# Layer norm of each unit with its tokens on the partitions, in a six-layer local-attention kernel on eight cores

## The chip, the cores and the metric

The kernel runs on all 8 cores of one Trainium2 chip. Each core computes two of the sixteen sequences on its own and exchanges nothing with the others. The metric is the device time of the slowest core in microseconds (us); smaller is better. TensorE is written PE, VectorE DVE, ScalarE ACT, GpSimd POOL; SP is the engine that issues most DMAs.

## The reference, cut to what matters

A pre-norm block with one small causal attention comes first, then six layers, each a local attention (window 32, 16 heads of 64) and a gated feed-forward layer. The feed-forward layer holds the layer norm that is changed:

```
def ffn_layer(x, g, bln, W1, b1, W2, b2):
    mu = x.mean(-1, keepdims=True)
    var = ((x - mu) ** 2).mean(-1, keepdims=True)
    xn = (x - mu) / jnp.sqrt(var + 1e-05) * g + bln
    hg = xn @ W1 + b1
    a, gate = jnp.split(hg, 2, -1)
    return a * jax.nn.gelu(gate, approximate=False) @ W2 + b2
...
for i in range(DEPTH):
    x = attn_layer(shift_tokens(x), Wqkv[i], ...) + x
    x = ffn_layer(shift_tokens(x), ln_g[i], ln_b[i], ...) + x
```

The sixteen sequences are 256 tokens of 128 features, everything in fp32.

## The kernel before, in words

A core's work is cut into **units** of 128 tokens: 2 sequences x 2 tiles x 6 layers = 24 units. A unit's attention runs in two halves of eight heads, here called n0 and n1 (n = 2u and 2u + 1). Residual and feed-forward inputs lie with the features on the partitions (X, Y: 128 features x tokens), queries and keys with the tokens on the partitions.

A unit goes through: projection of queries, keys and values of each half (three matmuls each, with weights and rows split in a high and a low part: w_hi, w_lo, xs_hi, xs_lo); squares (ACT) and their sums (DVE, `norms`); rotation by cosine and sine tables (DVE, `rotate_cos`, `rotate_sin`); an inverse root of the sums, nine small DVE steps in a chain (`root`); POOL adds the two parts of the rotation and multiplies by the root (`add`, `norm`); PE transposes, ACT copies out, scores; softmax (DVE `softmax_top`, `softmax_centre`, ACT `exponents`, DVE `softmax_total`, POOL `scale`); transposes, attention, output projection; Y = projection + X (DVE `add_attention`); layer norm; `hidden` (w1), gelu (ACT), gate (DVE), `ffn_out` (w2); X = result + Y (DVE `add_ffn`); the next layer's unit u + 4 reads that X.

The layer norm before has the features on the partitions throughout: PE multiplies by the centring matrix (`centred_rows`, L458), ACT squares (L1009), PE sums the squares over the partitions by a matmul with a column of 1/128 (L463), DVE takes the result out of PSUM (`variance`, L740) into a seventeenth column beside the sixteen head sums of half n1 of unit u + 2, so that the root chain of that half yields its inverse root too. PE spreads the root over 128 columns (`root_rows`, L469), ACT copies it out (L1014), DVE multiplies (`normalise`, L778) and adds the bias (`add_bias`, L787).

There is no scheduler at run time. Each engine has a list written out by hand at the end of its block: `for i in range(UNITS + ...)`, with `at(i, lag)` giving the unit that stands `lag` turns behind. Engines run their lists in order, and semaphores (`wait`) hold them back. All cross-engine order follows from these lists. Ahead of the lists stands a prologue: the loads (SP, and the weights `raw` by ACT), the first layer norm, causal attention and second layer norm of both sequences (`means`, `deviations`, `normed`), and the split of the first layer's weights (ACT w_hi, POOL w_lo). At the end `finish` transposes the last four units back and adds them to the input.

Of the kernel before, what the change touches and what calls it, by code (L numbers as in the profile page):

```python
# [19 lines left out]
ALU = mybir.AluOpType  # L20
# [38 lines left out]
def constants():  # L59
# [4 lines left out]
    c["mean"] = np.full((128, 1), 1.0 / D, np.float32)  # L64
# [58 lines left out]
def build(nc, a, out):  # L123
    with ExitStack() as ctx:
# [42 lines left out]
        f_r = sb("f_r", [128, TILE])  # L167
# [6 lines left out]
        mean = sb("mean", [128, 1])  # L174
# [18 lines left out]
        for r, room in enumerate(rooms):  # L193
# [9 lines left out]
        names = """x_load id_load cload causal_load mload wload wo_load ffn_load qks_load out_done  # L203
# [6 lines left out]
            wo_done y_done xc_done fsq_ready var_done rb_done r_copied fn_mul fn_ready  # L210
# [29 lines left out]
        def _(sp):  # L240
# [5 lines left out]
            sp.dma_start(wmask_f, a["wmask"]).then_inc(W.mload, 16)  # L246
# [14 lines left out]
            load_qks(0)  # L261
            sp.dma_start(vecs[:], a["vecs"]).then_inc(W.mload, 16)
            sp.dma_start(centre[:], a["centre"]).then_inc(W.mload, 16)
            sp.dma_start(mean[:], a["mean"]).then_inc(W.mload, 16)
# [32 lines left out]
        def _(pe):  # L297
# [46 lines left out]
            pe.wait_ge(W.mload, 16 * 4)  # L344
# [108 lines left out]
            def centred_rows(u):  # L453

                _, b, t = where(u)
                wait(pe, W.y_done, 2 * u + 2)
                wait(pe, W.fn_ready, u)
                mm(p_f[:, 128:256], centre[:], shifted(Y, b, t), start=True, stop=True).then_inc(W.xc_done, 1)  # L458

            def variance(u):  # L460

                wait(pe, W.fsq_ready, u + 1)
                mm(p_f[:, 0:1], f_sq[:], mean[:], start=True, stop=True).then_inc(W.var_done, 1)  # L463

            def root_rows(u):

                wait(pe, root_step[1], ROOT * (u + 3))
                r = root_y[:, 1, 2 * HPC:2 * HPC + 1]
                mm(p_f[:, 256:384], r.to_broadcast([128, 128]), ident[:], start=True, stop=True).then_inc(W.rb_done, 1)  # L469
# [47 lines left out]
            for i in range(UNITS + 14):  # L517
                for u in at(i, 5):
                    hidden(u, 0)
                for u in at(i, 3):  # L520
                    transposes(CPU * u + 1, 1)
                for u in at(i, 5):
                    hidden(u, 2)
                for u in at(i, 4):
                    out_projection(u, 0)
                for u in at(i, 3):
                    scores(CPU * u + 1)
                for u in at(i, 5):
                    hidden(u, 1)
                for u in at(i, 2):  # L530
                    project_high(CPU * u + 1, 0)
                    project_low(CPU * u + 1, 0)
                for u in at(i, 3):
                    probs_transposed(CPU * u)
                for u in at(i, 2):
                    project_high(CPU * u + 1, 1)
                for u in at(i, 4):
                    out_projection(u, 1)
                for u in at(i, 5):
                    ffn_out(u)  # L540
                for u in at(i, 2):
                    project_low(CPU * u + 1, 1)
                    transposes(CPU * u, 1)
                for u in at(i, 4):
                    centred_rows(u)
                for u in at(i, 3):
                    attend(CPU * u)
                for u in at(i, 2):
                    transposes(CPU * u, 0)
                for u in at(i, 4):  # L550
                    variance(u)
                for u in at(i, 2):
                    project_high(CPU * u, 2)
                    project_low(CPU * u, 2)
                for u in at(i, 1):
                    project_high(CPU * u, 0)
# [647 lines left out]
```

## Time and profile before

| | |
|---|---|
| median of 3 runs (lowest, highest) | 518.5 us (517.05, 550.99) |
| the profiled execution's own time | 516.13 us |
| its span, slowest core (all cores 510.5 to 514.2) | 514.2 us |
| busy PE, DVE | 453.5 us (88%), 447.5 us (87%) |
| busy ACT, POOL | 398.0 us (77%), 329.6 us (64%) |

The span runs from the first to the last instruction of a core; the device time is 1.93 us longer. A busy PE is not PE at its peak, as matmuls overlap and their ends are modelled. The timeline gives the start and duration of each instruction. On DVE the durations of neighbours overlap by some 0.08 us, so the cost of an instruction is read from its start to the start of the next. The execution at 550.99 us is a disturbed one, and nothing is read from it.

### The profile page before, as it was taken

To read this page: it belongs to the slowest core of one execution; us is meant where nothing else is said; L and a number is where in the kernel's file an instruction comes from. 1 tells how busy PE (TensorE), PEld (TensorE's weight loads), DVE (VectorE), ACT (ScalarE), POOL (GpSimd) and SP (SyncE) were. 2 spreads that over 40 slices of the span, in tenths; PEclk is the share of its full clock that TensorE was granted. 3 is DMA by queue.
4 is the path that set the end of the run, shared out by engine and by line. 5 is a ranking of instruction groups with operands and counts; after the bars stand their busy time and mean duration, and the time that the engine had idled before them with its cause. 6 is when DMAs were issued, how large, how long until landed. Compare 5 with 4: busy or idle time off the path is not lost. (4 is left out here: it accounts for less than half of the span.)

```text
span 514.2 us, 14578 instructions; the slowest of 8 cores (510.5 to 514.2 us)
## 1 busy us (share of the span) xinstructions
PE 453.5 (88%) x5144; PEld 372.0 (72%) x5144; DVE 447.5 (87%) x1264; ACT 398.0 (77%) x766; POOL 329.6 (64%) x298
## 2 busy tenths in 40 slices
PE   0544778999999999999999999999999999999965
PEld 0232557878888887888878888788888878887754
DVE  0578897999999999999999999999999999999652
ACT  1443655988989988998979899889989888889740
POOL 5143776867768677786858778677786766566200
PEclk9965769999999999999999999999999999999995
DMA  7303101107100126110053011071101120110100
GB/s 242 108 1 122 43 0 44 33 22 225 45 26 19 32 60 197 35 45 17 17 151 138 2 44 32 22 220 50 42 1 34 55 86 19 42 32 2 43 2 20
DMA packets 19891, 30.47 MB, mean 59 GB/s; under 512 B 2286, under 2 KB 12524, under 8 KB 19052
## 3 DMA queue, kind: packets, MB, share of 16 engines
q1 hardware_dynamic: 19676, 27.97, 17.6%
q10 hardware_dynamic: 144, 1.57, 0.9%
q8 instruction: 42, 0.69, 0.6%
q14 instruction: 29, 0.24, 0.1%
HBM read 18.26 MB, written 0.26 MB: 36 GB/s over the span
## 5 line engine op out<-in xcount | busy, mean ns | idle before, releaser
L1127 POOL TENSOR_TENSOR rotated<-rotated,root_y 128x512 f32<-128x512 f32 x96 | 99.2, 1044 | 95.1 <-DVE root_y L604 91.6
L1115 POOL TENSOR_TENSOR rotated<-rotated,turned 128x512 f32<-128x512 f32 x96 | 122.7, 1279 | 24.0 <-DVE rotated L690 19.4
L959 ACT ACTIVATE squares<-bank 128x512 f32<-128x512 f32 x96 | 54.6, 595 | 43.5 <-PE bank L372 43.5
L365 PE MATMUL bank<-w_lo,xs_hi 128*128 128x512 f32 x144 | 70.1, 487 | 13.3 <-DVE turned L702 9.5
L702 DVE TENSOR_TENSOR turned<-bank,tab 128x512 f32<-128x512 f32 x96 | 65.9, 686 | 1.8 <-ACT squares L959 1.1
L707 DVE TENSOR_REDUCE ssq<-squares 128x8 f32<-128x512 f32 x96 | 63.0, 679 | 2.5 <-ACT squares L959 2.5
L690 DVE TENSOR_TENSOR rotated<-bank,tab 128x512 f32<-128x512 f32 x96 | 63.5, 682 | 1.1 <-ACT squares L959 0.4
L387 PE MATMUL bank<-ident,rotated 128*128 128x128 f32 x384 | 61.9, 286 | 1.4 <-POOL rotated L1127 1.3
L436 PE MATMUL bank<-pt,vring 128*64 128x64 f32 x1536 | 58.3, 228 | 4.9 <-ACT X L891 1.5
L436 PEld LDWEIGHTS bank<-pt,vring 128*64 128x64 f32 x1536 | 51.7, 139 | 12.4 <-ACT pt L891 7.8
L366 PE MATMUL bank<-w_hi,xs_hi 128*128 128x512 f32 x144 | 59.3, 412 | 0.0
L891 ACT ACTIVATE qbd<-bank 64x512 f32<-64x512 f32 x96 | 56.7, 591 | 3.1 <-PE bank L387 1.9
L1096 POOL TENSOR_TENSOR w_lo<-raw,w_hi 128x512 fp32r<-128x512 f32 x36 | 46.0, 1297 | 19.8 <-ACT w_hi L891 19.8
L891 ACT ACTIVATE pt<-bank 64x512 f32<-64x512 f32 x96 | 56.3, 587 | 2.2 <-PE bank L418 1.0
L1119 POOL TENSOR_TENSOR probs<-probs,total 128x512 f32<-128x512 f32 x48 | 50.2, 1045 | 11.8 <-DVE total L763 11.3
L406 PEld LDWEIGHTS bank<-k_t,qbd 128*64 128x64 f32 x1536 | 48.7, 138 | 12.0 <-issue 12.0
L372 PE MATMUL bank<-w_hi,xs_lo 128*128 128x512 f32 x144 | 56.5, 420 | 0.0
L406 PE MATMUL bank<-k_t,qbd 128*64 128x64 f32 (+1 forms) x1536 | 55.3, 225 | 0.0
L448 PE MATMUL bank<-ot,wo 128*128 128x128 f32 x384 | 50.6, 275 | 0.0
L387 PEld LDWEIGHTS bank<-ident,rotated 128*128 128x128 f32 x384 | 44.4, 144 | 8.0 <-POOL rotated L1127 3.1
L448 PEld LDWEIGHTS bank<-ot,wo 128*128 128x128 f32 x384 | 48.3, 191 | 2.0
L365 PEld LDWEIGHTS bank<-w_lo,xs_hi 128*128 128x128 f32 x144 | 28.7, 199 | 28.8 <-DVE turned L702 25.2
(115 smaller groups left out, 910.9 us busy)
## 6 DMA issues: line engine op xcount, KB each, us to landing
vring<-vring SPq DMA_DIRECT2D x48, 192.0 KB, 2.5
raw<-in_wqkv SPq DMA_DIRECT2D x5, 1536.0 KB, 9.7
wo<-in_wo SPq DMA_DIRECT2D x6, 512.0 KB, 5.5
w<-in_w SPq DMA_DIRECT2D x6, 341.0 KB
raw<-in_wqkv ACTq DMA_DIRECT2D x1, 1536.0 KB, 9.5
vring<-vring SPq DMA_DIRECT2D x24, 64.0 KB, 2.2
qks<-in_qks SPq DMA_DIRECT2D x6, 128.0 KB, 2.5
w<-in_w SPq DMA_DIRECT2D x6, 128.0 KB
```

The costliest lines, as they stand in the source:

```text
L365: mm(dst[:], xh, w_lo[:, buf, cols], start=True, stop=False)
L366: mm(dst[:], xh, w_hi[:, buf, cols], start=False, stop=False)
L387: ins = transpose(bank[:, 128 * hp:128 * hp + 128], rotated[:, n % 2, s, 128 * hp:128 * hp + 128], ident[:])
L406: ins = mm(p_s[64 * p:64 * p + 64, at + skip:at + 2 * WIN], qbd[:, n % 2, hp, w, :, :].rearrange("p e t -> p (e t)"), k_t[:, slot, hp, WIN ...
L436: ins = mm(o[:, :, j, :], vring[:, n % RING_V, j, 128 * hp + DH * k:128 * hp + DH * k + DH], pt[:, n % 2, 2 * quad + j, p, :, WIN * k:WIN ...
L448: ins = mm(p_f[:, 0:TILE], wo[:, layer % 2, PAIRS * hh + k, :], ot[:, (CPU * u + hh) % RING_V, k, :], start=(hh == 0 and k == 0), stop=(hh ...
L690: v.tensor_tensor(rotated[:, n % 2, s, :].rearrange("p (h d) -> p h d", h=HPC), src, cos, ALU.mult).then_inc((W.rot_q, W.rot_k)[s], 1)
L702: v.tensor_tensor(turned[:, n % 2, s, :].rearrange("p (h x f) -> p h x f", h=HPC, x=2), swapped, sin, ALU.mult).then_inc((W.rot_q, W.rot_k ...
L707: v.tensor_reduce(ssq[:, n % 2, HPC * s:HPC * s + HPC], squares[:, n % 2, s, :].rearrange("p (h d) -> p h d", h=HPC), AX.X, ALU.add).then_ ...
L891: return A(dst, src, ACT.Copy)
L1115: gp.tensor_tensor(x, x, turned[:, n % 2, s, :], ALU.add).then_inc((W.add_q, W.add_k)[s], 1)
L1127: gp.tensor_tensor(x, x, root_y[:, n % 2, HPC * s:HPC * s + HPC].unsqueeze(2).to_broadcast([128, HPC, DH]), ALU.mult).then_inc((W.norm_q, ...
```

## The change: what it does

Five things change.

- **The layer norm turns.** `centred_rows` swaps the two operands of the centring matmul, so its result has the tokens on the partitions. ACT squares it and sums each row by its accumulator into f_var. `variance` on DVE reads f_var (SBUF) in place of PSUM. ACT then scales the centred rows by the root, one number per partition (`scaled_rows`), PE transposes once (`rows_back`), and one DVE instruction multiplies by g and adds the bias (`normalise`). The variance matmul, the matmul that spreads the root, the constant `mean` and `add_bias` go.
- **The lists of PE, DVE, ACT and POOL are written in another order** with other lags.
- **The first loads are reordered.** ACT issues the load of `raw` only when x has landed; the mask is loaded after `qks` and has a semaphore of its own; `mean` is not loaded.
- **POOL's early work waits.** Its last two memsets wait for the first layer norm; its weight splits wait in three steps, for the row maxima of the causal attention and for the two halves of the second layer norm.
- **`finish`** stands one turn behind `ffn_out` on PE (lag 9 against 8), where before it stood six turns behind (11 against 5).

```
-        mm(p_f[:, 128:256], centre[:], shifted(Y, b, t), ...).then_inc(W.xc_done, 1)
-    def variance(u):                                   # PE
-        wait(pe, W.fsq_ready, u + 1)
-        mm(p_f[:, 0:1], f_sq[:], mean[:], ...).then_inc(W.var_done, 1)
-    def root_rows(u):
-        wait(pe, root_step[1], ROOT * (u + 3))
-        mm(p_f[:, 256:384], r.to_broadcast([128, 128]), ident[:], ...).then_inc(W.rb_done, 1)
+        mm(p_f[:, 128:256], shifted(Y, b, t), centre[:], ...).then_inc(W.xc_done, 1)
+    def rows_back(u):
+        wait(pe, W.xn_ready, u + 1)
+        transpose(p_f[:, 256:384], f_x[:], ident[:]).then_inc(W.xn_back, 1)
...
     def variance(u):                                   # DVE
-        wait(dve, W.var_done, u + 1)
-        v.tensor_scalar(ssq[:, 1, 16:17], p_f[:, 0:1], LN_EPS, ROOT_SCALE, ALU.add, ALU.mult)
+        wait(dve, W.fsq_ready, u + 1)
+        v.tensor_scalar(ssq[:, 1, 16:17], f_var[:, u % 2, :], ROOT_SCALE / D, ROOT_SCALE * LN_EPS, ...)
...
-        v.scalar_tensor_tensor(p_f[:, 128:256], p_f[:, 128:256], vecs[.., V_G], f_r[:], ALU.mult, ALU.mult)
-    def add_bias(u):
-        v.tensor_scalar(f_n[:], p_f[:, 128:256], vecs[.., V_B], None, ALU.add)
+        v.tensor_scalar(f_n[:], p_f[:, 256:384], vecs[.., V_G], vecs[.., V_B], ALU.mult, ALU.add)
...
     def ffn_squares(u):                                # ACT
-        A(f_sq[:], p_f[:, 128:256], ACT.Square)
+        A(f_sq[:], p_f[:, 128:256], ACT.Square, accum_out=f_var[:, u % 2, :])
-    def root_out(u):
-        copy(f_r[:], p_f[:, 256:384])
+    def scaled_rows(u):
+        wait(act, root_step[1], ROOT * (u + 3))
+        A(f_x[:], p_f[:, 128:256], ACT.Copy, scale=root_y[:, 1, 16:17])
...
+    act.wait_ge(W.x_load, 16)                          # ACT, first instruction
     act.dma_start(raw[:], a["wqkv"][0])
...
+    pool.wait_ge(W.a_normed, B)                        # POOL, ahead of two memsets
+    pool.wait_ge(W.a_max, B)                           # ahead of w_lo splits 0, 1
+    pool.wait_ge(W.y_normed, 1)                        # ahead of 2, 3
+    pool.wait_ge(W.y_normed, 2)                        # ahead of 4, 5
```

The new DVE list, one turn (half n0 is `CPU * u`, half n1 `CPU * u + 1`; the number is the lag):

```
root(n0,5,6) root(n0,6,7) root(n0,7,9) 5 | softmax_centre(n1) 6 | gate(2) 8 | add_attention 7 | add_ffn 8
rotate_cos(n1,q) rotate_sin(n1,q) 5 | softmax_total(n1) 6 | rotate_sin(n1,k) 5 | variance 7
rotate_cos(n1,k) norms(n1,k) norms(n1,q) root(n1,0,5) 5 | split_later_rows 4 | root(n1,5,9) 5
softmax_top(n0) 5 | finish 8 (last four units) | softmax_centre(n0) 5 | norms(n0,q) rotate_cos(n0,k) 4
normalise 7 | softmax_total(n0) 5 | rotate_sin(n0,k) rotate_sin(n0,q) norms(n0,k) rotate_cos(n0,q) 4
softmax_top(n1) 5 | gate(0) 7 | root(n0,0,1) 4 | gate(1) 7 | root(n0,1,2) root(n0,2,5) 4
```

**First place: DVE at the end of the layer norm, in the middle of the program.** `f_n` is the normalised input of `hidden`. Before:

```order
L707 TENSOR_REDUCE ssq<-squares 128x8
L747 TENSOR_REDUCE top<-bank 128x8
L778 SCALAR_TENSOR_TENSOR bank<-bank,vecs,f_r 128x128
L787 TENSOR_SCALAR f_n<-bank,vecs 128x128
L707 TENSOR_REDUCE ssq<-squares 128x8
L754 TENSOR_TENSOR probs<-bank,top 128x512
L724 TENSOR_SCALAR ssq<-ssq 128x16
```

Now:

```order
L737 TENSOR_REDUCE top<-bank 128x8
L744 TENSOR_TENSOR probs<-bank,top 128x512
L697 TENSOR_REDUCE ssq<-squares 128x8
L680 TENSOR_TENSOR rotated<-bank,tab 128x512
L770 TENSOR_SCALAR f_n<-bank,vecs 128x128
L750 TENSOR_REDUCE total<-probs 128x8
L753 RECIPROCAL total<-total 128x8
```

Two instructions have become one (L770), and the reduction of the scores to their maxima now stands directly ahead of the subtraction that reads them.

**Second place: DVE at the root chain of half n0** (`root_y`, `root_t` and `ssq` 16 columns wide), in the middle of the program. Before, other work stood between its steps:

```order
L593 TENSOR_SCALAR root_y<-ssq 128x16
L702 TENSOR_TENSOR turned<-bank,tab 128x512
L747 TENSOR_REDUCE top<-bank 128x8
L595 TENSOR_TENSOR root_t<-root_y 128x16
L597 SCALAR_TENSOR_TENSOR root_t<-root_t,ssq 128x16
L599 SCALAR_TENSOR_TENSOR root_y<-root_t,root_y 128x16
L595 TENSOR_TENSOR root_t<-root_y 128x16
L794 SCALAR_TENSOR_TENSOR hid<-bank,vecs,hid 128x128
L601 TENSOR_TENSOR root_t<-root_t,ssq 128x16
L603 SCALAR_TENSOR_TENSOR root_t<-root_t 128x16
L604 SCALAR_TENSOR_TENSOR root_y<-root_t,root_y 128x16
```

Now:

```order
L777 SCALAR_TENSOR_TENSOR hid<-bank,vecs,hid 128x128
L714 TENSOR_SCALAR ssq<-ssq 128x16
L777 SCALAR_TENSOR_TENSOR hid<-bank,vecs,hid 128x128
L583 TENSOR_SCALAR root_y<-ssq 128x16
L585 TENSOR_TENSOR root_t<-root_y 128x16
L587 SCALAR_TENSOR_TENSOR root_t<-root_t,ssq 128x16
L589 SCALAR_TENSOR_TENSOR root_y<-root_t,root_y 128x16
L585 TENSOR_TENSOR root_t<-root_y 128x16
L591 TENSOR_TENSOR root_t<-root_t,ssq 128x16
L593 SCALAR_TENSOR_TENSOR root_t<-root_t 128x16
L594 SCALAR_TENSOR_TENSOR root_y<-root_t,root_y 128x16
L744 TENSOR_TENSOR probs<-bank,top 128x512
```

The eight steps after the first now follow one another with nothing between.

**Third place: DVE around `variance`, and what POOL does at that time.** DVE now, in the rotation of half n1:

```order
L680 TENSOR_TENSOR rotated<-bank,tab 128x512
L692 TENSOR_TENSOR turned<-bank,tab 128x512
L750 TENSOR_REDUCE total<-probs 128x8
L753 RECIPROCAL total<-total 128x8
L692 TENSOR_TENSOR turned<-bank,tab 128x512
L730 TENSOR_SCALAR ssq<-f_var 128x1
L680 TENSOR_TENSOR rotated<-bank,tab 128x512
L697 TENSOR_REDUCE ssq<-squares 128x8 x2
L714 TENSOR_SCALAR ssq<-ssq 128x16
```

POOL now, from the root of half n0 on (L1121 multiplies by the root, L1109 adds the parts of the rotation, L1113 scales the probabilities):

```order
L1121 TENSOR_TENSOR rotated<-rotated,root_y 128x512
L1109 TENSOR_TENSOR rotated<-rotated,turned 128x512
L1121 TENSOR_TENSOR rotated<-rotated,root_y 128x512
L1109 TENSOR_TENSOR rotated<-rotated,turned 128x512
L1113 TENSOR_TENSOR probs<-probs,total 128x512
L1109 TENSOR_TENSOR rotated<-rotated,turned 128x512
L1121 TENSOR_TENSOR rotated<-rotated,root_y 128x512 x2
```

`variance` stood behind two sums of squares and directly ahead of its root chain before (L740, then L724); now it stands ahead of a rotation, while POOL's chain of four multiplications and additions and its scaling follow the root of n0.

## Rows read from the trace of the kernel before

**Rows 1.** Page, first line: span and instructions.
```profile
span 514.2 us, 14578 instructions; the slowest of 8 cores (510.5 to 514.2 us)
```

**Rows 2.** Busy time and count of each engine in one stretch, clock, DMA share, GB/s.
```profile
200.00:300.00 100.00, 98.03 (x1190) 81.59 (x1191) 95.70 (x271) 89.72 (x172) 74.45 (x67) 1.00 0.21 65
```

**Rows 3.** Waits from 100 to 460 us: total, times, longest.
```profile
PEld bank L365 <- DVE turned L702: 17.8, 40, 0.6
...
DVE f_n L787 <- DVE bank L778: 0.2, 1, 0.2
```

**Rows 4.** DVE timeline, four marks: start, duration, line, form.
```profile
44.75 1.27 DVE L707 TENSOR_REDUCE ssq<-squares 128x8 f32<-128x512 f32 x2
...
83.05 0.43 DVE L724 TENSOR_SCALAR ssq<-ssq 128x16 f32<-128x16 f32 x1
...
463.06 0.17 DVE L724 TENSOR_SCALAR ssq<-ssq 128x16 f32<-128x16 f32 x1
...
477.76 0.18 DVE L604 SCALAR_TENSOR_TENSOR root_y<-root_t,root_y 128x17 f32<-128x17 f32 x1
```

**Rows 5.** DVE timeline of one unit in the middle.
```profile
320.33 0.67 DVE L760 TENSOR_REDUCE total<-probs 128x8 f32<-128x512 f32 x1
321.04 0.20 DVE L763 RECIPROCAL total<-total 128x8 f32<-128x8 f32 x1
...
322.69 0.17 DVE L597 SCALAR_TENSOR_TENSOR root_t<-root_t,ssq 128x16 f32<-128x16 f32 x1
...
323.11 0.18 DVE L595 TENSOR_TENSOR root_t<-root_y 128x16 f32<-128x16 f32 x1
323.20 0.34 DVE L794 SCALAR_TENSOR_TENSOR hid<-bank,vecs,hid 128x128 f32<-128x128 f32 x1
...
334.49 0.35 DVE L778 SCALAR_TENSOR_TENSOR bank<-bank,vecs,f_r 128x128 f32<-128x128 f32 x1
334.88 0.35 DVE L787 TENSOR_SCALAR f_n<-bank,vecs 128x128 f32<-128x128 f32 x1
335.14 0.67 DVE L707 TENSOR_REDUCE ssq<-squares 128x8 f32<-128x512 f32 x1
335.74 0.68 DVE L754 TENSOR_TENSOR probs<-bank,top 128x512 f32<-128x512 f32 x1
336.33 0.58 DVE L724 TENSOR_SCALAR ssq<-ssq 128x16 f32<-128x16 f32 x1
```

**Rows 6.** POOL timeline beside it.
```profile
324.12 1.04 POOL L1127 TENSOR_TENSOR rotated<-rotated,root_y 128x512 f32<-128x512 f32 x1 [1.76 <-DVE root_y L604]
...
328.78 1.05 POOL L1119 TENSOR_TENSOR probs<-probs,total 128x512 f32<-128x512 f32 x1
...
335.47 1.41 POOL L1106 TENSOR_TENSOR tab<-rot,qks 128x256 f32<-128x256 f32 x2
```

**Rows 7.** Timeline of the prologue, DVE and POOL.
```profile
12.16 0.42 DVE L586 TENSOR_REDUCE vring<-x_tok 128x2 f32<-128x256 f32 x1 [12.16 <-DMA x_tok<-in_x]
...
40.90 2.50 POOL L1096 TENSOR_TENSOR w_lo<-raw,w_hi 128x512 fp32r<-128x512 f32 x2 [10.00 <-ACT w_hi L891]
40.94 1.26 DVE L597 SCALAR_TENSOR_TENSOR vring<-vring 128x2 f32<-128x2 f32 x1
```

**Rows 8.** DMA issues: count, KB each, median us from issue to landing.
```profile
raw<-in_wqkv SPq DMA_DIRECT2D x5, 1536.0 KB, 9.7
wo<-in_wo SPq DMA_DIRECT2D x6, 512.0 KB, 5.5
...
out<-x_tok SPq DMA_DIRECT2D x4, 64.0 KB, 1.6
```

**Rows 9.** Chain that ended last, two PE pieces of the last unit's layer norm: start, us.
```profile
498.39 0.40 PE bank L463 x2
...
500.92 0.51 PE bank L469 x2
```

**Rows 10.** DVE timeline, last of the four final additions.
```profile
511.93 0.29 DVE L818 TENSOR_TENSOR x_tok<-x_tok,bank 128x128 f32<-128x128 f32 x1 [0.90 <-PE bank L515]
```

More of the change, by code:

```diff
@@ L540, in _ @@
                     ffn_out(u)
[L541 to L554, printed above, removed]
@@ new lines, in _ @@
+                for u in at(i, 5):
+                    rotate_cos(CPU * u + 1, 0)
+                    rotate_sin(CPU * u + 1, 0)
+                for u in at(i, 6):
+                    softmax_total(CPU * u + 1)
+                for u in at(i, 5):
+                    rotate_sin(CPU * u + 1, 1)
+                for u in at(i, 7):
+                    variance(u)
+                for u in at(i, 5):
+                    rotate_cos(CPU * u + 1, 1)
+                    norms(CPU * u + 1, 1)
+                    norms(CPU * u + 1, 0)
@@ new lines, in _ @@
+                for u in at(i, 5, 2):
+                    root(CPU * u + 1, 0, 5)
+                for u in at(i, 4):
+                    split_later_rows(u)
+                for u in at(i, 5, 2):
+                    root(CPU * u + 1, 5, ROOT)
+                for u in at(i, 5):
+                    softmax_top(CPU * u)
+                for u in last_units(i, 8):
+                    finish(u)
+                for u in at(i, 5):
+                    softmax_centre(CPU * u)
+                for u in at(i, 4):
+                    norms(CPU * u, 0)
+                    rotate_cos(CPU * u, 1)
@@ new lines, in _ @@
+                for u in at(i, 7):
+                    normalise(u)
+                for u in at(i, 5):
+                    softmax_total(CPU * u)
+                for u in at(i, 4):
+                    rotate_sin(CPU * u, 1)
+                    rotate_sin(CPU * u, 0)
+                    norms(CPU * u, 1)
+                    rotate_cos(CPU * u, 0)
+                for u in at(i, 5):
+                    softmax_top(CPU * u + 1)
+                for u in at(i, 7):
+                    gate(u, 0)
@@ L873, in _ @@
[L873 to L883 removed]
+                    root(CPU * u, 1, 2)
+                    root(CPU * u, 2, 5)
@@ L1159, in _ @@
                     norm(CPU * u + 1, 1)
+                for u in at(i, 38):
+                    split_next_weights(u)
+                for u in at(i, 34):
+                    later_tables(u)
+                for u in at(i, 37):
+                    scale(CPU * u)
+                for u in at(i, 36):
+                    add(CPU * u, 1)
+                    norm(CPU * u, 1)
+                    add(CPU * u, 0)
 _INS = {"x": "L0_attn_x", "wqkv": "L0_ffn_Wqkv", "wo": "L0_ffn_Wo", "w1": "L0_ffn_W1", "w2": "L0_ffn_W2"}
```

299 lines of the change are left out of this document (127 added, 172 removed).

## The prediction

> **What bounds the kernel now.** I read the busy times by stretch first, then the waits, then the timelines. In the middle DVE is busy 95.7 of 100 us and PE 98.0 [rows 2], and the waits say which one leads: from 100 to 460 us DVE waits for others 0.2 us in all, while PE's weight loads wait 17.8 us for DVE's rotations [rows 3]. So DVE works without a pause and the rest follows it. A unit's period T is therefore the sum of DVE's steps, and POOL matters only where it stops DVE.
>
> Four marks on DVE cut the span [rows 4]: the loop's first reduction (44.75), the third unit's first root step (83.05), the last unit's (463.06), the end of the last half-n1 root (477.76 + 0.18). So 514.2 [rows 1] = 44.75 prologue + 38.3 filling + 21 x 18.10 + 14.9 + 36.3 tail. I price the change against these five pieces of the profiled execution (516.13 us; 1.93 us outside the span; 2.4 us under the median of the three runs, 518.5).
>
> **Prologue.** DVE stands until 12.16 us for x, 256 KB [rows 7], loaded beside the 1.5 MB of raw that ACT issues at the same moment. With raw held back until x is there, x should land as such a transfer does later: 64 KB take 1.6 us, 512 KB 5.5 us [rows 8], by size 3.3 us for 256 KB. Issued at 0.74 us in the timeline, it lands near 4.1 us instead of 12.16: -8.1. The ends are -5.9 (as slow as the 512 KB) and 0. Raw, 1.5 MB, takes 9.7 us later on [rows 8] and then lands near 14; its first use on ACT stands behind the projections of the first attention, so I price it as hidden. The mask stands two places later on SP's queue and is read by DVE at about that point too. If either is late the first attention waits: 0 to +2, inside the range. The other transfers move up or go, and nothing waits for them early.
>
> Next, POOL stops DVE here. A root step that takes 0.17 us in the loop [rows 5] took 1.26 us and ended at 42.20, as the first of POOL's two weight splits did (half of 2.50 us from 40.90); the step behind it stood likewise until the second split's end at 43.40 [rows 7]. Two steps took 2.46 us instead of two times 0.21: -2.0, since POOL now waits for that layer norm. The splits of chunks 2 and 3 land instead on the short operations just ahead (0 to +1.2), and other early splits leave earlier ones alone (0 to -1.5); I keep -2.0 for all of it. The loop starts at 44.75 - 8.1 - 2.0 = 34.7.
>
> **Filling.** In the new list the first root of a unit stands behind six 512-column operations, where it stood behind two reductions; at 0.60 each (335.14 to 335.74 [rows 5]) the mark is 2.3 us later in the turn: 40.6. It is not lost: what lies between this mark and the end of the n1 root shrinks. I count there eight 512-column operations (4.8 and 0.1), seventeen root steps (3.6) and nine short ones (2.5): 11.0 instead of 14.9.
>
> **The period.** DVE's list against the old one, from starts to starts [rows 5]:
> - two instructions become one: 334.49 to 334.88 goes, -0.39;
> - n0's root chain loses what stood between its steps. A step followed by its reader costs 0.21 (322.69 to 323.11 are two), followed by other work 0.09 (323.11 to 323.20): two places, +0.21 net of the first;
> - the xs_lo subtraction moves into n1's chain: -0.12;
> - maxima directly ahead of their reader: a reduction then costs 0.71 (320.33 to 321.04) instead of 0.60, +0.11; a reciprocal ahead of a rotation +0.12;
> - the first step of n0's root (L724). At 336.33 it took 0.58 us and ended at 336.91, as POOL's table work did (335.47 + 1.41 [rows 6]); unhindered it took 0.17 (463.06 [rows 4]), its start-to-start then 0.07. In the old order it often meets POOL (0.43 and 0.58 us in [rows 4, 5]) and costs about 0.4; in the new one POOL's addition for this half ends about when it starts: -0.3, with +0.15 back where a weight split precedes;
> - the first step of n1's root now comes as POOL ends its second addition: +0.2.
>
> Sum: -0.39 + 0.21 - 0.12 + 0.23 - 0.15 + 0.2 = 0.0, T = 18.1; with half of the small additions hidden, 18.0, which I take. So the saved DVE work pays for the tighter order. Bounds 17.7 (no collisions) and 18.4 (scores that arrive 0.3 us late for their maxima: POOL's chain after n0's root, then PE's transposes, attention, values, projections and scores in a row, come out within 0.2 us of DVE). 21 T = 378.
>
> PE saves the variance matmul and most of `root_rows`, about 0.5 us a unit. That is worth nothing in the middle, since PE waits for DVE; without that cover it would show as 0.5 a unit. ACT's added accumulator read lies in ACT's idle tenth [rows 2]; without it, +0.2 a unit.
>
> **Tail.** From the end of the n1 root all is one chain. Three of the four final additions (0.29 + 0.90 waiting for PE [rows 10], 1.19 each, one after the other) move under the last units: -3.6. The last two units' norms run in the open: the variance matmul (0.40) and the spreading one (0.51) [rows 9] and the second DVE instruction (0.39) go, an accumulator read and one transpose come (0.2 + 0.28): -0.85 each, -1.7. 36.3 becomes 31.0 (29 to 34).
>
> **Sum:** 34.7 + 40.6 + 378 + 11.0 + 31.0 = 495.3, with 1.93 497.2 against 516.13. Held against the median instead it is 499.6; I forecast 499 us.
>
> **Rival 1: POOL stops the turned variance.** It now reads and writes SBUF, as L724 does, which waits for POOL's end; from PSUM (L740) it did not have to. It comes 5.1 us after n0's last root step starts: 0.09, five 512-column operations (3.1), a reciprocal (0.24) and five short ones (1.65). POOL's scaling starts 0.25 + 4.66 = 4.9 us after that step (324.12 to 328.78) and holds 1.05 [rows 6], so the variance would end near 6.0 instead of 5.25: +0.7 in each unit. 0.1 comes back from the late scores: 22 x 0.6 = +13, 512 us. For it: the same kind of instruction at L724. Against: it has one element per partition, not sixteen, and no row shows such a one beside a busy POOL. Nearest by operation is L724, nearest by width L740; I take no stop as the likelier, by a little. The Trainium skill (VectorE: DVE Perf Modes, Mode 2×_2P) lets a one-source fp32 operation in SBUF use both ports when its outer count is even, or odd and equal on both sides, and its page SBUF — State Buffer (Who interferes with whom) says such an operation and a GpSimd one exclude each other for the whole instruction. [...] L724's row agrees with the exclusion (0.58 us against 0.17); no row here shows a count of one.
>
> **Rival 2, slower: POOL's addition lands inside n0's root chain.** POOL follows n1's root with two multiplications, two splits, a scaling and an addition, 7.2 us; DVE reaches n0's chain 7.1 us after it. If POOL is 1.2 us later than I lay it, each unit's chain stands for that addition (1.28), on top of rival 1: T = 18.0 + 0.6 + 1.2 = 19.8, 21 x 1.8 = +38, 537 us. It decides from a stop of some 0.8 us on (T over 19.4: 499 + 21 x 1.4 = 528). Against: the 7.2 and 7.1 move together, and nine units carry no split.
>
> **Rival 3: x lands no sooner,** since SP's other loads fill the rings as raw did: +8, 507 us. Against: x is first in its queue.
>
> **How the numbers follow.** Forecast 0.53, rival 1 0.35, rival 2 0.06, rival 3 0.06. The forecast's own range is 490 to 506. To hold 8 in 10 the range must take in most of rival 1 (508 to 516): 490 to 514. Faster by over 2% (under 508.1 us; 2% is about what a measurement of this kernel can tell from no change): the forecast, rival 3 mostly, and the lower fifth of rival 1: 0.62. Within 2%: 0.32. Slower: 0.06.
>
> **What would show each step.** DVE's first reduction of x at 4 to 5 us, not 12; no root step over 1 us in the second prologue norm; the loop's first reduction near 35 us; one `f_n` instruction of 0.35 us and still no DVE waits in the middle; the distance of two variance steps 18.0 us; the variance at 0.15 us (forecast) or about 0.9 (rival 1); three final additions ahead of the last unit's. A period over 18.4, or waits of DVE for scores, would make the prediction wrong.

## The result, and the profile after

The changed kernel takes **493.52 us** (median of 4 runs, 493.43 to 494.23) against 518.02 us (4 runs) for the kernel before: ratio 0.9536, 95% interval 0.9516 to 0.9556. 499 us was forecast. The ratio, and the medians and ratios of the experiments, leave out runs in which a whole die ran at a lower clock, such as the one of 550.99 us among those before, without which their median is 517.54 us.

The profiled execution took 494.23 us. The page of it, its first line, its busy times and the granted TensorE clock in 40 slices:

```profile
span 492.3 us, 14388 instructions; the slowest of 8 cores (488.2 to 492.3 us)
...
PE 439.9 (89%) x5025; PEld 361.6 (73%) x5072; DVE 434.7 (88%) x1240; ACT 401.9 (82%) x790; POOL 327.7 (67%) x298
...
PEclk9999899999999999999999999999999999999988
```

Outside the span lie 1.93 us, as before. The four marks of [rows 4], now on DVE's timeline of after (start, duration, line, form):

```profile
35.43 0.69 DVE L697 TENSOR_REDUCE ssq<-squares 128x8 f32<-128x512 f32 x1
...
72.68 0.28 DVE L714 TENSOR_SCALAR ssq<-ssq 128x16 f32<-128x16 f32 x1
...
448.56 0.17 DVE L714 TENSOR_SCALAR ssq<-ssq 128x16 f32<-128x16 f32 x1
...
459.17 0.18 DVE L594 SCALAR_TENSOR_TENSOR root_y<-root_t,root_y 128x17 f32<-128x17 f32 x1
```

They cut the span into the forecast's five pieces (us):

| piece | before | forecast | after | after less forecast |
|---|---|---|---|---|
| prologue, to the loop's first reduction | 44.75 | 34.7 | 35.43 | +0.7 |
| filling, to the third unit's root | 38.3 | 40.6 | 37.25 | -3.35 |
| 21 units | 380.0 (18.10 each) | 378.0 (18.0) | 375.88 (17.90) | -2.1 |
| on to the last n1 root's end | 14.9 | 11.0 | 10.8 | -0.2 |
| tail | 36.3 | 31.0 | 32.95 | +1.95 |
| span | 514.2 | 495.3 | 492.3 | -3.0 |

In the middle [rows 2] has become this (same columns: PE, PEld, DVE, ACT, POOL, clock, DMA share, GB/s):

```profile
200.00:300.00 100.00, 96.10 (x1170) 79.98 (x1180) 94.70 (x269) 91.36 (x177) 75.39 (x68) 1.00 0.18 57
```

DVE does not appear among the waits of 100 to 460 us (0.2 us before [rows 3]). PE's main ones there have changed: the weight loads that waited 17.8 us for DVE's rotations [rows 3] now wait for POOL's multiplied rotations and for f_n (total, times, longest):

```profile
PEld bank L385 <- POOL rotated L1121: 12.0, 20, 0.6
...
PEld bank L480 <- DVE f_n L770: 6.9, 20, 0.4
```

### The profile page after: what moved, and what is told of

It is laid out like the page before. It is cut to its first block, busy times and chain, and to the rows that moved or that the text cites. A ratio compares the mean times of both kernels' runs of the same rounds, so it can differ in the third digit from the quotient of the medians.

```text
span 492.3 us, 14388 instructions; the slowest of 8 cores (488.2 to 492.3 us)
## 1 busy us (share of the span) xinstructions
PE 439.9 (89%) x5025; PEld 361.6 (73%) x5072; DVE 434.7 (88%) x1240; ACT 401.9 (82%) x790; POOL 327.7 (67%) x298
## 4 chain that ended last, share of the span: by engine, by line
PE 33%; DVE 29%; POOL 17%; issue 13%; ACT 6%; DMA 1%; DVEq 1%; ACTq 0%; POOLq 0%
POOL rotated L1121 10%; POOL rotated L1109 6%; PE bank L404 6%; PE bank L434 6%; PE bank L363 4%; DVE turned L692 4%; DVE ssq L697 4%; PE bank L385 3%; PE bank L364 3%; PE bank L370 3%; DVE rotated L680 3%; DVE total L750 3%; ACT squares L941 2%; PE bank L416 2%; DVE hid L777 2%
## 5 line engine op out<-in xcount | busy, mean ns | idle before, releaser
L1121 POOL TENSOR_TENSOR rotated<-rotated,root_y 128x512 f32<-128x512 f32 x96 | 99.3, 1045 | 105.1 <-DVE root_y L594 101.6
L1109 POOL TENSOR_TENSOR rotated<-rotated,turned 128x512 f32<-128x512 f32 x96 | 123.0, 1281 | 0.5
L941 ACT ACTIVATE squares<-bank 128x512 f32<-128x512 f32 x96 | 56.7, 594 | 25.7 <-PE bank L370 25.6
L363 PE MATMUL bank<-w_lo,xs_hi 128*128 128x512 f32 x144 | 67.1, 466 | 5.9 <-DVE rotated L680 4.3
L680 DVE TENSOR_TENSOR rotated<-bank,tab 128x512 f32<-128x512 f32 x96 | 65.6, 683 | 1.3 <-ACT squares L941 0.6
L385 PE MATMUL bank<-ident,rotated 128*128 128x128 f32 x384 | 59.8, 282 | 7.1 <-POOL rotated L1121 7.0
L692 DVE TENSOR_TENSOR turned<-bank,tab 128x512 f32<-128x512 f32 x96 | 63.3, 680 | 0.5 <-ACT squares L941 0.5
L385 PEld LDWEIGHTS bank<-ident,rotated 128*128 128x128 f32 x384 | 43.3, 142 | 22.9 <-POOL rotated L1121 19.9
L1113 POOL TENSOR_TENSOR probs<-probs,total 128x512 f32<-128x512 f32 x48 | 50.1, 1044 | 14.0 <-DVE total L753 14.0
L370 PE MATMUL bank<-w_hi,xs_lo 128*128 128x512 f32 x144 | 58.8, 435 | 0.0
L480 PE MATMUL bank<-f_n,w 128*128 128x128 f32 (+1 forms) x288 | 50.1, 302 | 4.5 <-DVE f_n L770 1.0
```

Of the source, the lines that this page charges most:

```text
L363: mm(dst[:], xh, w_lo[:, buf, cols], start=True, stop=False)
L370: mm((p_q, p_k, p_v)[which][:], xs_lo[:, u % NT, :], w_hi[:, u // NT % 2, chunk_cols(hh * 3 + which)], start=False, stop=True).then_inc((W ...
L385: ins = transpose(bank[:, 128 * hp:128 * hp + 128], rotated[:, n % 2, s, 128 * hp:128 * hp + 128], ident[:])
L680: v.tensor_tensor(rotated[:, n % 2, s, :].rearrange("p (h d) -> p h d", h=HPC), src, cos, ALU.mult).then_inc((W.rot_q, W.rot_k)[s], 1)
L692: v.tensor_tensor(turned[:, n % 2, s, :].rearrange("p (h x f) -> p h x f", h=HPC, x=2), swapped, sin, ALU.mult).then_inc((W.rot_q, W.rot_k ...
L1109: gp.tensor_tensor(x, x, turned[:, n % 2, s, :], ALU.add).then_inc((W.add_q, W.add_k)[s], 1)
```

## The experiments

"Changed" is the kernel after the change. Times are medians, ratios are to the kernel before in the same comparison. Differences to the changed kernel (+8.0 and the like) are of medians from different comparisons; by the ratios they come out 0.1 to 0.8 us lower.

**1. Raw loaded at once** (changed kernel):

```diff
-            act.wait_ge(W.x_load, 16)
             act.dma_start(raw[:], a["wqkv"][0]).then_inc(W.wload, 16)
```

> The changed kernel, but ACT issues the load of raw at once, as the kernel before did, and does not wait for x. If the shared rings are what held x, its first reduction on DVE starts near 12 us again instead of 4.5, all marks behind it move by 7.5 us, and the time is 493.5 + 7.5 = 501 us (499 to 502). Rival: the late raw costs the first attention something, since the first mask multiplication came 13.7 us behind x where it came 12.6 behind it before; then loading raw at once gives back 1 to 4 us of the loss, and the time is 497 to 500 us, with the mask multiplication near 25 instead of 25.7.

501.52 us, ratio 0.9679 (0.9652 to 0.9706). DVE's timeline of its slowest core, the first reduction of x:

```profile
13.23 0.42 DVE L576 TENSOR_REDUCE vring<-x_tok 128x2 f32<-128x256 f32 x1 [13.23 <-DMA x_tok<-in_x]
```

x lands where it did before, and the whole kernel moves by it: the third unit's mark by 5.4 to 8.7 us over the cores, the period not at all (17.90). The first expectation holds, +8.0 us. A part of the rival holds too: on the median core x comes 8.3 us later, the loop's first reduction only 7.4. With raw at once the window mask held no core's first mask multiplication; in the changed kernel it held five (the account of the prologue below has the rows).

**2. POOL not held** (changed kernel):

```diff
-            pool.wait_ge(W.a_normed, B)
...
-            pool.wait_ge(W.a_max, B)
...
-            pool.wait_ge(W.y_normed, 1)
...
-            pool.wait_ge(W.y_normed, 2)
```

> The changed kernel without POOL's four waits in the prologue (for the first norms, the maxima and the two second norms), so that POOL clears and splits as early as its data allow. If POOL's splits stop the root steps of the second norms, as they did in the kernel before (1.26 and 1.2 us), those steps show over 1 us again, the loop's first reduction moves from 35.4 to 37 to 37.5, and the time is 495 to 496 us. Rival: the waits only move the stops on, to the two first root steps of 1.2 us that now stand at 45.8 and 63.1 us; then the loop starts later by 2 us, the third unit's mark stays near 72.7, and the time is 493 to 494 us.

498.77 us, ratio 0.9627 (0.9595 to 0.9659): +5.2, over both expectations. DVE's and POOL's timelines of the prologue say why; of the DVE rows the fourth ran freely, the other six were stopped:

```profile
4.49 2.94 DVE L578 TENSOR_SCALAR vring<-vring 128x2 f32<-128x2 f32 x1
...
11.11 0.71 DVE L601 TENSOR_SCALAR vring<-vring 128x2 f32<-128x2 f32 x1
...
21.13 1.65 DVE L630 TENSOR_TENSOR rotated<-rotated,vring 128x512 f32<-128x512 f32 x1
22.82 0.69 DVE L632 TENSOR_REDUCE rotated<-rotated 128x2 f32<-128x512 f32 x1
...
24.14 1.55 DVE L630 TENSOR_TENSOR ot<-ot,vring 128x512 f32<-128x512 f32 x1
...
36.81 1.26 DVE L587 SCALAR_TENSOR_TENSOR vring<-vring 128x2 f32<-128x2 f32 x1
38.10 1.19 DVE L589 SCALAR_TENSOR_TENSOR vring<-vring 128x2 f32<-128x2 f32 x1
...
5.61 1.79 POOL L1073 MEMSET pt<- 128x2048 f32 x1
```

The last row is what holds the first: POOL's memset of `pt` ends at 7.40 and the mean's 128x2 scaling at 7.43. The second is the table work, the two of 1.6 us are splits, and the last two root steps are the stops that the prediction priced. Before the change x came at 12.16 [rows 7], after the memsets; brought forward, x walks into them, and the wait for the first norms is what takes them away again.

**3. The kernel before, raw behind x** (only that line of experiment 1, added):

> The kernel before with one thing of the change: ACT waits for x ahead of the load of raw. If x alone was held by raw: first reduction of x near 4.5 us, and 518 - 7.5 = 510.5 us (509.5 to 511.5), the same amount as the load at once costs the changed kernel. Rival: something else on the way of the first attention (the mask, 16 KB more in the queue, or POOL's splits) comes due next, and only 3 to 5 us are gained: 513 to 515 us.

511.63 us, ratio 0.9875 (0.9847 to 0.9902). The first expectation put it at 510.5, the rival at 513 to 515; it lies between. x is reduced at 3.73 us on the slowest core, 8.4 sooner, yet the loop's first reduction comes at 38.5 to 40.2 us on the eight cores (median 38.8) instead of 43.4 to 45.5 (44.6): 5.8 sooner, while x itself is 8.2 sooner on the median core. Most of the missing 2.4 went to the memsets, as in experiment 2: the mean's scaling took 3.24 us here, from 4.19 on, and on the slowest core the products ahead of the first mask multiplication (PE L317) started 13.51 us behind x instead of 11.37. On five cores the mask took its part, as the rival had it: its cast waited until 18.0 to 19.5 us for a load, and the first mask multiplication stands right behind the cast. By the ratios the early x is worth 7.4 us in the changed kernel, with POOL held, and 6.5 here, without. These 0.9 us are less than the intervals (some 1.4 us each way), so the runs do not show in the time what holding POOL adds to an early x; the two long scalings show what x would meet without it.

**4. The kernel before, layer norm turned**, old order, old loads. The list edits:

```diff
 # PE
-                for u in at(i, 4):
-                    variance(u)
...
-                    root_rows(u)
+                    rows_back(u)
 # DVE
                     normalise(u)
-                    add_bias(u)
 # ACT
+                for u in at(i, 7):
+                    scaled_rows(u)
                 for u in at(i, 5):
                     values(CPU * u + 1)
-                for u in at(i, 7):
-                    root_out(u)
```

> The kernel before with its own order of work and its own loads, but with the turned layer norm: variance from ACT's accumulator, the root as a scale on ACT, one transpose, one DVE instruction for f_n (ACT's scaling stands one place earlier than the copy did). If DVE's work sets the period: 18.10 - 0.39 = 17.7 us in each of 21 units, -8.2, and -1.7 in the tail: 508 us (506 to 510). Then the new order of work costs 0.2 us a unit against the old one. First rival: PE or the order sets it, the saved 0.39 us turns into waits of DVE, T stays at 18.0 to 18.1 and the time is 515 to 517 us. Second rival: POOL stops the variance in SBUF, which shows as 0.5 to 1 us for it, T 18.3 or more, 520 us or more.

518.82 us, ratio 1.001 (0.9994 to 1.0026): **nothing**. The period is the first rival's, the time 2 us over its range, and the mechanism is another: no wait, but a longer stop. f_n is one instruction, the variance takes 0.15 us from SBUF, and the period is 18.11. DVE and POOL of one unit:

```profile
317.90 0.77 DVE L718 TENSOR_SCALAR ssq<-ssq 128x16 f32<-128x16 f32 x1
...
317.37 2.51 POOL L1085 TENSOR_TENSOR w_lo<-raw,w_hi 128x512 fp32r<-128x512 f32 x2
```

The first root step of n0 now starts 2.80 us behind n1's last one, where it started 3.13 behind before, meets the same POOL split, and ends with it (317.37 + half of 2.51 = 318.62): 0.77 us instead of the 0.43 of [rows 4].

**5. The same without the long splits**:

```diff
                 cols = chunk_cols(c)
+                if layer >= 2:
+                    cols = slice(cols.start, cols.start + 8)
```

> The kernel before with the turned layer norm and its own order, and POOL's splits of the weights of layers 3 to 6 cut to 8 of 512 columns (those low parts are not computed, so the output is not the reference's). In that kernel the first root step of half n0 lasted 0.77 us and ended with POOL's first split, 0.33 longer than with the old layer norm, which is what the layer norm had saved. If the stop took the saving up, then without the long split the step takes 0.17, and in the 12 units that carry such splits the period is 18.11 - 0.4 - 0.2 = 17.5 to 17.75 instead of 18.11; 518 - 12 x 0.4 to 0.6 = 511 to 513.5 us. Rival: PE, or the way from the n1 root over POOL back to the scores, sets the period: DVE waits for scores or squares instead, the period stays at 18.0 to 18.1, 516 to 518 us.

517.95 us, ratio 0.9994 (0.9976 to 1.0012): the rival. DVE's timeline of one unit:

```profile
302.46 0.16 DVE L718 TENSOR_SCALAR ssq<-ssq 128x16 f32<-128x16 f32 x1
...
304.85 0.69 DVE L754 TENSOR_REDUCE total<-probs 128x8 f32<-128x512 f32 x1 [0.43 <-ACT probs L976]
```

The stop is gone as expected (0.16 us), but the time is not won: DVE stands 0.43 us (0.58 in the unit before) for ACT's exponentials, and the period is 18.09 (17.96 to 18.30 from unit to unit). In the old order the saved instruction was spare twice over, behind POOL's split and then behind ACT. What in its turn holds ACT there I did not settle.

**6. Two instructions for f_n again** (changed kernel):

```diff
-                v.tensor_scalar(f_n[:], p_f[:, 256:384], vecs[:, layer, V_G:V_G + 1], vecs[:, layer, V_B:V_B + 1],
-                                ALU.mult, ALU.add).then_inc(W.fn_ready, 1)
+                v.tensor_scalar(p_f[:, 256:384], p_f[:, 256:384], vecs[:, layer, V_G:V_G + 1], None, ALU.mult
+                                ).then_inc(W.fn_mul, 1)
+                wait(dve, W.fn_mul, u + 1)
+                v.tensor_scalar(f_n[:], p_f[:, 256:384], vecs[:, layer, V_B:V_B + 1], None, ALU.add
+                                ).then_inc(W.fn_ready, 1)
```

> The changed kernel with f_n made by two DVE instructions again, a multiplication in place and an addition, as the kernel before had it; all else as changed. The old order gained nothing from going the other way (period 18.11 us with one instruction as with two). If DVE's sum sets the period in the new order, where no stop stands behind f_n, the period grows from 17.90 by what the second instruction holds, 0.33 to 0.39 us: 18.23 to 18.29, times 22, 500.8 to 502.1 us. Rival: another engine or POOL's chain sets the period here too and takes the instruction up: 17.90 to 18.0, 493.5 to 495.5 us.

502.24 us, ratio 0.9694 (0.9659 to 0.9729): +8.7. DVE's timeline:

```profile
323.31 0.35 DVE L770 TENSOR_SCALAR bank<-bank,vecs 128x128 f32<-128x128 f32 x1
323.69 0.35 DVE L773 TENSOR_SCALAR f_n<-bank,vecs 128x128 f32<-128x128 f32 x1
```

On the slowest core the third unit's root starts at 72.77 and the last's at 455.80: a period of 18.24, +0.34. The first expectation holds for the period; the time is 0.1 over its range. The same instruction is worth nothing in the old order and its full length in the new one.

**7 and 8. A wider variance** (changed kernel; `ssq` and `f_var` 16 wide, then 3):

```diff
-                v.tensor_scalar(ssq[:, 1, 2 * HPC:2 * HPC + 1], f_var[:, u % 2, :], ROOT_SCALE / D, ROOT_SCALE * LN_EPS,
+                v.tensor_scalar(ssq[:, 1, 2 * HPC:2 * HPC + 16], f_var[:, u % 2, :], ROOT_SCALE / D, ROOT_SCALE * LN_EPS,
```

> The changed kernel, but the variance step reads and writes 16 elements a partition instead of one (15 columns that nothing uses stand beside the variance). Both in SBUF, and POOL works on its scaling at that moment (312.21 to 313.25 us in the unit looked at, the step at 312.24). If the stop takes an instruction by its width, as the 16-wide first root steps are stopped and the one-wide variance is not, the step now lasts until POOL's scaling or addition ends, 0.8 to 1.1 us instead of 0.14; the period grows to 18.5 to 18.9 and the time is 507 to 514 us (what the first rival of the prediction priced). Rival: it is the source or the place in the order that spares the variance, not its width: 0.14 to 0.2 us, period 17.90, 493.5 to 495 us.

> The changed kernel with the variance step 3 elements wide (two columns that nothing uses beside the variance). One wide it took 0.14 us beside POOL's scaling, 16 wide 1.05. If only a single element is spared, it lasts to the end of POOL's scaling again, about 1.05 us, period 18.5, 507 us. Rival: odd widths are spared: 0.14 to 0.2 us, period 17.9, 493.5 us.

16 wide: 506.9 us, ratio 0.9789 (0.9754 to 0.9824). DVE and POOL:

```profile
318.94 1.05 DVE L730 TENSOR_SCALAR ssq<-f_var 128x16 f32<-128x16 f32 x1
...
318.91 1.05 POOL L1114 TENSOR_TENSOR probs<-probs,total 128x512 f32<-128x512 f32 x1
```

The step lasts as long as POOL's scaling; the period is 18.50. Three wide, a single execution without a ratio, 506.95 us. All 24 steps of it (min/median/max in ns, first and last start):

```profile
L730 DVE TENSOR_SCALAR ssq<-f_var x24: 169/1044/1196, 78.6 to 493.2; 128x3 f32<-128x3 f32 x24
```

The median step is held as the sixteen wide one is. Width decides, and of the three widths only the single element is spared.

**9. Final additions late** (changed kernel; `last_units` 14 on PE and 17 on DVE, the loops three and seven turns longer):

> The changed kernel with the four final additions behind everything else on PE and DVE, as the kernel before had them. If each costs 1.19 us one after the other, as before: 3 x 1.19 = +3.6 us, 497 us. Rival: the last unit's gates wait for gelu, and part of the additions hid behind nothing that counted (the tail came out 1.9 us longer than forecast because an addition stands ahead of the last unit's gates and costs there): then putting them late costs only 1.5 to 2.5 us, 495 to 496 us.

496.31 us, ratio 0.9577 (0.9547 to 0.9607): +2.8, between the two. DVE's timeline of the end, the first and the last of the four:

```profile
488.47 0.29 DVE L801 TENSOR_TENSOR x_tok<-x_tok,bank 128x128 f32<-128x128 f32 x1
...
492.02 0.29 DVE L801 TENSOR_TENSOR x_tok<-x_tok,bank 128x128 f32<-128x128 f32 x1 [0.90 <-PE bank L507]
```

From the last n1 root's end to the end of the span the median core takes 34.4 us, in the changed kernel 32.1: 2.3 of the tail.

**10. The first root step folded away, ACT's table early** (changed kernel with two additions):

```diff
-                A(squares[:, n % 2, s, :], (p_k if s else p_q)[:], ACT.Square).then_inc((W.sq_q, W.sq_k)[s], 1)
+                A(squares[:, n % 2, s, :, 0:DH], (p_k if s else p_q)[:].rearrange("p (h d) -> p h d", h=HPC), ACT.Square,
+                  scale=8.0 / 3.0).then_inc((W.sq_q, W.sq_k)[s], 1)
...
-                            ins = v.tensor_scalar(heads, heads, 1e-24, ROOT_SCALE, ALU.max, ALU.mult)
...
+            gp.memset(squares[:, :, :, :, DH:], 1e-24 * ROOT_SCALE).then_inc(W.pool_zero, 1)
...
+            A(f_sq[:, 0:B], Y[:, :, 0], ACT.Square)
             act.wait_ge(W.x_load, 16)
```

> The changed kernel with two things more. First, the first root step of each half (clamp at 1e-24 and factor, 128x16) is gone from DVE: ACT's square carries the factor as its scale, and a 65th column of each head, set once to the clamp's value, is added by the sum (a sum plus 1e-24 in place of the larger of both). Second, ACT runs a small square ahead of its wait for x, so that its table load of 1.28 us is done before x lands. If DVE's sum sets the period, half n0 saves 0.08 us and half n1 0.2 to 0.3 (0.31 from start to start, less what POOL's addition still stops of the next step): period 17.90 to 17.6 or 17.7, 21 x 0.2 to 0.3 = 4 to 6 us; the table 1.1 us; together 486.5 to 488.5 us. Rival: PE, which is busy 96 of 100 us, or the scores, for which DVE's maxima already start 0.2 us late, set the period from here: 17.8 to 17.9, and 490.5 to 492.5 us.

491.93 us, ratio 0.949 (0.9472 to 0.9508), the fastest kernel here that computes the whole reference, by 1.6 us; the rival. The period is still 17.90. DVE's waits of 100 to 460 us (total, times, longest), and two rows of its timeline:

```profile
DVE top L731 <- PE bank L405: 5.8, 19, 0.3
```

```profile
17.29 0.70 DVE L624 CAST wmask<-squares 128x1024 bf16<-128x1024 f32 x1 [7.29 <-DMA squares<-in_wmask]
...
315.70 0.69 DVE L731 TENSOR_REDUCE top<-bank 128x8 f32<-128x512 f32 x1 [0.32 <-PE bank L405]
```

What DVE saved it now stands for n0's scores, 0.3 us in each unit. The early table was lost too: the first norm came 1.1 us sooner after x, and then DVE stood for the mask, which landed at 17.29 (16.0 to 17.3 on the eight cores, all of which waited for it).

**11. Half of one attention left out**, on top of 10:

```diff
-                        for j in range(2):
+                        for j in range(1 if n % CPU == 0 and n >= 2 * CPU else 2):
```

> The kernel with the folded root step (492.0 us, period 17.90, DVE waiting 0.3 us a unit for the scores of half n0), and on PE half of the 32 attention products of half n0 left out from the third unit on, 0.6 us of the 5.4 between the q transposes and the scores (the output is not the reference's). If the way from n0's root over POOL and PE back to the maxima sets the period, it gets shorter until DVE's own sum is next, 17.90 - 0.3 = 17.55 to 17.65, DVE's waits for the scores go, and the time is 492 - 21 x 0.3 = 485.5 to 487.5 us. Rival: the scores wait for something else that arrives then (ACT's copies of q and k, POOL's multiplication), the products left out become waits of PE, and period and time stay: 17.85 to 17.9, 491 to 492 us.

486.1 us, ratio 0.939 (0.9355 to 0.9425). The first expectation holds, and more: the period falls to 17.46. DVE's timeline, two variance steps in a row:

```profile
306.24 0.15 DVE L724 TENSOR_SCALAR ssq<-f_var 128x1 f32<-128x1 f32 x1
...
323.70 0.14 DVE L724 TENSOR_SCALAR ssq<-f_var 128x1 f32<-128x1 f32 x1
```

Of 0.6 us less PE work ahead of the scores 0.4 reach the period; in the middle DVE waits for scores no more. The 0.4 is DVE's whole stand ahead of the maxima in experiment 10: they started 0.50 us behind the root step ahead of them there, and 0.09 here. At 17.46 DVE's own steps set the period.

## Why the prediction was right or wrong

**Prologue: mechanisms right, two terms off.** DVE's and ACT's timelines of after:

```profile
4.46 0.42 DVE L576 TENSOR_REDUCE vring<-x_tok 128x2 f32<-128x256 f32 x1 [4.46 <-DMA x_tok<-in_x]
...
18.16 0.69 DVE L628 TENSOR_TENSOR rotated<-bank,vring 128x512 f32<-128x512 f32 x1 [2.21 <-PE bank L315]
...
33.45 0.16 DVE L585 TENSOR_TENSOR vring<-vring 128x2 f32<-128x2 f32 x1
...
4.91 1.28 ACT L881 ACT_TABLE_LOAD   x1 [4.91 <-DMA x_tok<-in_x]
```

DVE's on core 4:

```profile
16.76 0.69 DVE L623 CAST wmask<-squares 128x1024 bf16<-128x1024 f32 x1 [5.69 <-DMA squares<-in_wmask]
17.37 0.69 DVE L628 TENSOR_TENSOR rotated<-bank,vring 128x512 f32<-128x512 f32 x1
```

x comes at 4.46, near the forecast 4.1, against 12.16 [rows 7]; no root step of the second norm exceeds 0.17 us.

The first term that failed is the late mask, "0 to +2, inside the range", which the sum took as nothing. From x to the first mask multiplication (L628) the slowest core took 13.70 us, where it had taken 12.61 (12.16 to 24.77); over the cores the stretch grew from 12.1 to 12.6 us to 12.7 to 13.75. On five of the eight cores, core 4 among them, DVE stood until the window mask had landed; its cast is ahead of the multiplication in the list, though the multiplication does not read it. A cast further back was not run. On the other three PE's products came last, and on the slowest these took 2.07 us instead of 1.12 (last section). ACT's table load of 1.28 us, which had run while everyone waited for x, now stands between x and ACT's first square. The forecast did not name it, but alone it decides nothing here: POOL's table work no longer holds two steps of the first norm for 0.65 us each, and experiment 10, without it, only waited longer for the mask.

The second is -2.0 for POOL's stops. From the multiplication to the loop's first reduction every core took 17.2 to 17.3 us instead of 20.0: -2.7. The second norm gives 2.0 of them, as priced. The rest is the mask addition behind that multiplication, which a split had held (1.38 us from 25.49 before, 0.69 after), one of the "0 to -1.5" that were left out. So +1.1, +0.4 for x and -0.7 leave the +0.7 of the table, and that the piece fits so well is partly luck. The 5.2 us of experiment 2 are another comparison: what an early x would meet if POOL were not held, the memsets above all, which had ended before a late x came. Rival 3 is out.

**Filling: the largest miss, and a fault of the base.** The list's +2.3 was set on 38.3 us of one core. The 70 to 80 us window of that core (first) and of core 0, both before:

```profile
70.00:80.00 10.00, 8.49 (x57) 6.76 (x56) 7.42 (x19) 6.86 (x15) 7.57 (x7) 0.60 0.09 26
...
70.00:80.00 10.00, 9.32 (x122) 8.12 (x123) 7.76 (x19) 7.85 (x17) 6.54 (x7) 0.83 0.10 28
```

The granted clock has two levels, 1.2 and 2.4 GHz; a mean of 0.60 of the higher one is mostly the lower. The slowest core's 512-column products took 0.63 us each until 77 us, core 0's 0.40 from 74 us on. (The counts, 57 matmuls against 122, exaggerate: 64 small ones start on the slowest core just behind the window.) Between the same two marks core 0 took 35.9 us and the others but the slowest 35.7 to 35.9; after the change all eight take 37.0 to 37.5. So the list costs +1.4 rather than +2.3, and 2.4 us of the piece belong to that one core and go with its lower clock; I had read them as the kernel's.

**Period: the size nearly right (18.0 against 17.90), the reason not.** DVE's timeline of a unit after, and POOL beside it:

```profile
307.23 0.17 DVE L594 SCALAR_TENSOR_TENSOR root_y<-root_t,root_y 128x16 f32<-128x16 f32 x1
...
311.52 0.20 DVE L753 RECIPROCAL total<-total 128x8 f32<-128x8 f32 x1
311.64 0.68 DVE L692 TENSOR_TENSOR turned<-bank,tab 128x512 f32<-128x512 f32 x1
312.24 0.14 DVE L730 TENSOR_SCALAR ssq<-f_var 128x1 f32<-128x1 f32 x1
...
314.26 0.28 DVE L714 TENSOR_SCALAR ssq<-ssq 128x16 f32<-128x16 f32 x1
...
316.13 0.18 DVE L594 SCALAR_TENSOR_TENSOR root_y<-root_t,root_y 128x17 f32<-128x17 f32 x1
316.41 0.69 DVE L737 TENSOR_REDUCE top<-bank 128x8 f32<-128x512 f32 x1
...
318.94 0.40 DVE L770 TENSOR_SCALAR f_n<-bank,vecs 128x128 f32<-128x128 f32 x1
```

```profile
309.90 1.04 POOL L1121 TENSOR_TENSOR rotated<-rotated,root_y 128x512 f32<-128x512 f32 x1
...
312.21 1.04 POOL L1113 TENSOR_TENSOR probs<-probs,total 128x512 f32<-128x512 f32 x1
313.21 1.29 POOL L1109 TENSOR_TENSOR rotated<-rotated,turned 128x512 f32<-128x512 f32 x1
```

Right: one f_n instruction (0.40 us, 0.31 to the next start; the term -0.39 measured 0.34 in experiment 6); n0's first root step no longer meets POOL; n1's ends with POOL's addition at 314.54. Wrong in size: that step costs 0.31 from start to start instead of 0.23, +0.08 where +0.2 stood. The +0.12 for a reciprocal ahead of a rotation did not come: both cost 0.12 from start to start, where one of the two had cost 0.24. Nor did the +0.15 for units with a weight split: n0's first step took 0.16 to 0.17 us in all 20 units from 100 to 460 us. And "T is the sum of DVE's steps" failed as a rule for what a step is worth. The maxima start 0.28 us after the root step ahead of them, where work that waits for nothing starts after 0.09: 0.19 of each unit is already a wait for the scores, too short for the list of waits, and DVE's own steps come to 17.71. Read around, the period is a ring in which each piece starts as the one ahead of it ends: n0's root ends at 307.40; POOL's two multiplications and an addition, to 310.94; PE's transposes, attention, projections and scores, to 316.36; DVE from the maxima to the end of the next n0 root, 8.9. That such a ring sums to the period is no proof; the experiments are. Experiment 10 shortened DVE mostly outside the ring and won nothing in the period, 11, on top of 10, shortened PE inside it and won 0.4, 6 lengthened DVE inside it and lost 0.34. The prediction had this only as an upper bound ("scores that arrive 0.3 us late"); it is what sets T. In the old order the change's saved instruction is worth nothing (4, 5), and with two instructions the new order ran at 18.24 (6), slower than the old one's 18.10; so the gain of 0.2 a unit belongs to the order and the turned layer norm together.

**Rival 1 fell on the width.** The variance took 142 to 145 ns in each of the 20 units from 100 to 460 us, while POOL scaled (312.21 to 313.25). I had set L724's row (sixteen wide, stopped) against L740's (one wide, PSUM); experiments 7 and 8 show that one element decides. The price was right: 512 us forecast for a stop, 506.9 measured with one that was made, from a base 5.5 us lower than forecast. The Trainium skill (VectorE: DVE Perf Modes, Mode 2×_2P) ties the two-port form to an outermost dimension other than one that is even, or odd and equal on both sides. Three and sixteen wide agree with it (1.04 and 1.05 us). The prediction named the rule without "other than one"; a single element has no such dimension, and its 0.14 us agrees with the rule as it stands. Rival 2, the slower side, needed POOL inside n0's chain; in the units looked at its steps start 0.21 us apart.

**Tail: right direction, 1.95 short.** Three of the four final additions do stand ahead of the last unit's:

```profile
459.87 0.28 DVE L801 TENSOR_TENSOR x_tok<-x_tok,bank 128x128 f32<-128x128 f32 x1
...
472.26 0.29 DVE L801 TENSOR_TENSOR x_tok<-x_tok,bank 128x128 f32<-128x128 f32 x1
...
483.22 0.29 DVE L801 TENSOR_TENSOR x_tok<-x_tok,bank 128x128 f32<-128x128 f32 x1
...
490.05 0.29 DVE L801 TENSOR_TENSOR x_tok<-x_tok,bank 128x128 f32<-128x128 f32 x1 [0.70 <-PE bank L507]
```

They are worth 2.1 to 2.8 us (experiment 9: 2.1 by the ratios, 2.3 by the tails, 2.8 by the medians), not 3.6. The rest is again the choice of core: the tail is 30.8 to 33.0 us over the eight cores after, median 32.1, and 36.3 to 36.9 before, so the slowest core was the best case before and nearly the worst after. On medians it shrank by 4.5 of the 5.3 forecast, which leaves about 2 us for the shorter norm chain (1.7 forecast).

The misses of -3.35 and -2.1 against +0.7 and +1.95 make the -3.0 on the span; that they cancel in part is luck. 499 had moreover been set 1.8 us over the sum of 497.2, for the median of the runs before.

## What to carry to other kernels

Before pricing a saved instruction, ask which ring it lies on: the same DVE instruction was worth 0 us in one order of work and 0.34 us a unit in another, and saving off the ring bought only waits. Read the pieces of a span on several cores, since the slowest one carries its own low-clock stretch. A transfer that comes earlier changes what its first readers meet, so look for what used to be over by then.

## What the runs showed of the hardware

A DVE instruction of one element a partition in SBUF ran in 0.14 us beside POOL work that held three- and sixteen-element ones for 1.05. Two POOL memsets in a row, which read nothing, held a 128x2 scaling on DVE for 2.94 us, to the end of the second.

One pair of PE products in the first attention ran at two speeds. PE's timeline of the changed kernel, then of the kernel before:

```profile
15.98 2.07 PE L315 MATMUL bank<-rotated 16*128 16x256 f32 x4
...
23.53 1.12 PE L317 MATMUL bank<-rotated 16*128 16x256 f32 x4
```

The granted clock reads 1.00 in both stretches (16 to 18 and 22 to 26 us). When x lands does not decide it: the pair took 1.13 us with x at 3.72 (experiment 6, slowest core) and 2.07 with x at 13.34 (experiment 5). The runs do not tell what does.
